# Input chunks in chunk order, and the opening of the first stage reordered, in a four-stage two-layer kernel

**Trace summary.** One profiled execution on the slowest core, in us unless ns is written; L12 is line 12 of the kernel. 1 busy time (PEld: TensorE's weight loads), 2 busy tenths in 40 slices (PEclk: granted clock), 3 DMA queues, 4 the chain that ended last, 5 costly groups with the idle time before them and its releaser, 6 DMA issues.

```text
span 2898.1 us, 35776 instructions; the slowest of 8 cores (2840.0 to 2898.1 us)
## 1 busy us (share of the span) xinstructions
PE 2169.1 (75%) x11570; PEld 1084.9 (37%) x11570; DVE 1117.0 (39%) x1947; ACT 843.6 (29%) x1285; POOL 583.8 (20%) x786
## 2 busy tenths in 40 slices
PE   1667587777778999869889796628587593885887
PEld 1445455445454444324444343213132231222433
DVE  0033344444443222124444343536454441324666
ACT  0133233333332111112222121122344452692222
POOL 1212222222111111013223232322212110000212
PEclk9978778878778999979999898759789797897999
DMA  8819699988657333445586825430311306101111
GB/s 150 164 44 110 94 139 132 117 117 124 95 107 160 110 116 117 149 167 175 185 266 169 231 70 188 136 116 2 131 45 37 117 1 131 59 1 67 59 59 58
DMA packets 102180, 326.99 MB, mean 113 GB/s; under 512 B 36098, under 2 KB 53250, under 8 KB 93442
## 3 DMA queue, kind: packets, MB, share of 16 engines
q0 software_dynamic: 35296, 182.01, 32.4%
q1 hardware_dynamic: 66706, 142.72, 15.7%
HBM read 575.56 MB, written 131.33 MB: 244 GB/s over the span
## 4 chain that ended last, share of the span: by engine, by line
PE 55%; DMA 12%; DVE 12%; issue 7%; ACT 4%; another core or an unknown queue 3%; POOL 3%; SPq 1%; POOLq 1%; DVEq 0%; ACTq 0%
PE psm L1219 8%; PE psm L574 5%; PE psx L1219 5%; PE psm L1178 4%; PE psm L1186 4%; PE psx L1200 3%; DMA m_w<-w2b,m_widx 3%; PE psx L1758 3%; PE psm L698 3%; PE psr L1717 2%; PE psm L1743 2%; DMA a_den<-a_rcol 2%; DMA a_yb<-ys,slot 2%; PE psm L710 2%
## 5 line engine op out<-in xcount | busy, mean ns | idle before, releaser
L1803 ACT ACTIVATE a_p<-psm,a_negb 128x1024 bf16<-128x1024 f32 (+1 forms) x320 | 299.9, 986 | 305.6 <-PE psm L1743 303.3
L1219 PE MATMUL psm<-m_w,m_xT 128*128 128x512 bf16 x1248 | 281.7, 384 | 10.2 <-DMA m_w<-w1b,m_widx 6.3
L1758 PE MATMUL psx<-a_p,a_v 128*65 128x512 bf16 (+3 forms) x640 | 185.0, 373 | 95.1 <-DVE a_p L1896 53.1
L1219 PE MATMUL psx<-m_w,m_hT 128*128 128x512 bf16 x624 | 149.7, 395 | 51.2 <-ACT m_hT L1286 38.0
L1219 PEld LDWEIGHTS psm<-m_w,m_xT 128*128 128x128 bf16 x1248 | 123.3, 99 | 162.3 <-issue 19.1
L1282 ACT ACTIVATE m_h<-m_hb 128x512 bf16<-128x512 f32 x78 | 48.9, 629 | 309.8 <-DVE m_hb L1405 301.2
L1743 PE MATMUL psm<-a_qt,a_kt 64*128 64x512 bf16 (+3 forms) x640 | 120.0, 370 | 20.1 <-ACT a_p L1803 17.1
L801 ACT CAST d_PT<-psm 128x512 bf16<-128x512 f32 x96 | 57.0, 594 | 262.8 <-PE psm L608 262.8
L1200 PE MATMUL psx<-m_w,m_zh 128*128 128x512 bf16 x512 | 113.3, 383 | 16.8 <-DVE m_xz L1394 12.0
L1178 PE MATMUL psm<-xb,m_w 128*128 128x512 bf16 x512 | 124.0, 386 | 0.8 <-ACTq L326 0.8
L1186 PE MATMUL psm<-xb,m_w 128*128 128x512 bf16 x512 | 121.5, 380 | 0.0
(11 more groups left out here) (302 smaller groups left out, 3972.1 us busy)
## 6 DMA issues: line engine op xcount, KB each, us to landing
ys<-m_yt SPq DMA_DIRECT2D x39, 512.0 KB
w1b<-w1T POOLq DMA_DIRECT2D x8, 2048.0 KB, 30.5
w3b<-w3T POOLq DMA_DIRECT2D x8, 2048.0 KB, 30.8
w2b<-w2T POOLq DMA_DIRECT2D x8, 2048.0 KB, 30.8
xs<-c_zero SPq DMA_DIRECT2D x39, 256.0 KB, 22.4
m_xg<-xs SPq DMA_DIRECT2D x39, 256.0 KB
d_xf<-xin SPq DMA_DIRECT2D x16, 512.0 KB, 4.8
d_xtk<-xtok SPq DMA_DIRECT2D x16, 512.0 KB, 5.2
```

Of the source, the lines that this page charges most:

```text
L1219: i = t.matmul(bank[half][:], xT[:, d, :], w[:, d * D + half * 512:d * D + half * 512 + 512], start=d == 0, stop=d == ND - 1)
L1758: i = t.matmul(k.psx[hi][0:65, c0:512], q.V65[kb][:, h * 65:h * 65 + 65], q.P[s % 4][:, hi, c0:512], start=kb == 0, stop=kb == 4 * qc + 3)
L1803: i = s.activation(q.P[n % 4][:, :, c0:512], k.sp[n % 2][:, :, c0:512], AF.Exp, bias=q.negb[qc % 2][:, hp:hp + 1], scale=0.125)
```

**Starting point.**

| | us |
|---|---|
| median of 3 runs | 2908.38 (2903.18 to 3061.3) |
| profiled execution, its own time | 2899.68 |
| its span (slowest core, core 7) | 2898.1 |
| spans of the 8 cores | 2840.0 to 2898.1, granted clock 0.869 to 0.877 |
| PE busy | 2169.1 (75%) |
| DVE busy | 1117.0 (39%) |
| ACT busy | 843.6 (29%) |
| POOL busy | 583.8 (20%) |
| software DMA queue q0 | 182.01 MB, 32.4% of 16 engines |
| hardware DMA queue q1 | 142.72 MB, 15.7% of 16 engines |
| chain that ended last | PE 55%, DMA 12%, DVE 12%, issue 7% |

**Computes.**

```python
q, k = _l2norm(split(x @ Wq)), _l2norm(split(x @ Wk))     # H = 4 heads of 256
v = split(x @ Wv)
beta = sigmoid(x @ Wbeta)                                  # [B, H, N]
# per token: err = (v - k.S) * beta;  S = S + k (x) err;  o = q.S
o = o * rsqrt(mean(o * o) + eps) * g_norm
x = layernorm(x + o.reshape(B, N, H * Dv) @ Wo)
# then: x = layernorm(x + mixture of 8 experts, top 2, + shared expert)
#       x = layernorm(x + causal attention);  x = layernorm(x + gated channel mix)
```

**Patch.** The input is stored chunk by chunk in DRAM (each partition's 1024 floats of a chunk contiguous) instead of as the transpose of the whole. Chunks 2 and 3 get buffers of their own, borrowed from `a.r`. `bslot` is loaded ahead of chunk 0; PE does the beta of chunks 0 to 3 before it waits for the tables; the weight loads are issued after the tables and chunks 0 to 3 have landed. The opening casts and does beta for 6 chunks instead of 8, chunks 4 and 5 after the first q projection; in the loop chunk i+8 is handled in iteration i (before i+10), its load is issued an iteration earlier, and its cast comes after `o_scale`. In the opening the q projections and `q_norm2` interleave differently. The 39 zero stores go out three per iteration from iteration 0.

```diff
--- before.py
+++ after.py
@@ -130,7 +130,7 @@
     nc = c.nc
     k = Box()
     c.inp = {}
-    for nm, shp, dt in [("xin", [D, NTOK], F32), ("xtok", [NTOK, D], F32)] + CONSTS + WEIGHTS:
+    for nm, shp, dt in [("xin", [NT * 128, D], F32), ("xtok", [NTOK, D], F32)] + CONSTS + WEIGHTS:
         c.inp[nm] = nc.dram_tensor(nm, shp, dt, kind="ExternalInput").ap()
     c.out = nc.dram_tensor("out", [NTOK, D], F32, kind="ExternalOutput").ap()
     SB = c.SB
@@ -190,6 +190,7 @@
     a.oto = SB("d_oto", [128, D], BF16)
     a.OT = [SB(f"d_OT{i}", [128, 8, 128], BF16) for i in range(2)]
     a.r = [SB(f"d_r{i}", [128, D], F32) for i in range(2)]
+    a.xf += [r[:].rearrange("p (n t) -> p n t", n=ND) for r in a.r]
     a.xtk = SB("d_xtk", [128, D], F32)
     a.xT = SB("d_xT", [128, 8, 128], F32)
     a.gws = SB("d_gws", [128, 64], F32)
@@ -348,35 +349,44 @@
 
 def x_chunk(i):
 
-    return i + 10 if i + 10 < NT else None
+    return i + 8 if i + 8 < NT else None
+
+
+def x_home(ch):
+
+    return ch if ch in (2, 3) else ch % 2
+
+
+def x_last(ch):
+
+    return ch - 4 if ch in (4, 5) else ch - 2
 
 
 def l0a_sp(c, k, y):
     a = k.a
-    xin = c.inp["xin"].rearrange("(n p) t -> p n t", p=128)
-
     def load_x(ch):
-        if ch >= 2:
-            c.sig("l0_x_cast").wait_ge(y, ch - 2)
-            c.sig("l0_beta_full").wait_ge(y, ch - 2)
-        c.sig(f"ld_xf{ch % 2}").then_inc(
-            y.dma_start(out=a.xf[ch % 2][:], in_=xin[:, :, ch * 128:(ch + 1) * 128]), ch, by=16)
-
+        if ch >= 4:
+            c.sig("l0_x_cast").wait_ge(y, x_last(ch))
+            c.sig("l0_beta_full").wait_ge(y, x_last(ch))
+        c.sig(f"ld_xf{x_home(ch)}").then_inc(
+            y.dma_start(out=a.xf[x_home(ch)][:], in_=c.inp["xin"][ch * 128:(ch + 1) * 128, :].rearrange("p (n t) -> p n t", n=ND)), ch, by=16)
+
+    c.sig("ld_bslot").then_inc(y.dma_start(out=a.bslot[:], in_=c.inp["dwbeta"]), 0, by=16)
     load_x(0)
-    for dst, nm in ((a.bslot, "dwbeta"), (k.id_f, "c_id_f"), (a.id_bf, "c_id_bf"), (a.sl, "c_sl"),
+    for dst, nm in ((k.id_f, "c_id_f"), (a.id_bf, "c_id_bf"), (a.sl, "c_sl"),
                     (a.su, "c_su"), (a.ui, "c_ui"), (a.gnb, "dgnb"), (a.gws, "gwT")):
         c.sig("ld_const").then_inc(y.dma_start(out=dst[:], in_=c.inp[nm]), "all", by=16)
-    for ch in range(1, 8):
+    for ch in range(1, 7):
         load_x(ch)
-    for b in range(NB):
-        c.sig("z_rows").then_inc(y.dma_start(out=k.xs[b * 128:(b + 1) * 128, :], in_=c.inp["c_zero"]), "all", by=16)
     for i in iters():
-        if x_chunk(i) is not None:
-            load_x(x_chunk(i))
+        if x_chunk(i + 1) is not None:
+            load_x(x_chunk(i + 1))
         if 0 <= i < NT:
             if i >= 1:
                 c.sig("l0_d_res").wait_ge(y, i - 1, 1)
             c.sig("ld_xtk").then_inc(y.dma_start(out=a.xtk[:], in_=c.inp["xtok"][i * 128:(i + 1) * 128, :]), i, by=16)
+            for b in range(3 * i, min(3 * i + 3, NB)):
+                c.sig("z_rows").then_inc(y.dma_start(out=k.xs[b * 128:(b + 1) * 128, :], in_=c.inp["c_zero"]), "all", by=16)
         e = i - 2
         if 0 <= e < NT:
             c.sig("l0_d_x1").wait_ge(y, e)
@@ -385,12 +395,9 @@
 
 def l0a_pool(c, k, g):
     a = k.a
-    for slot, nm in ((a.wq, "dwq"), (a.wk, "dwk"), (a.wv, "dwv"), (a.wo, "dwo")):
-        c.sig("ld_" + nm).then_inc(g.dma_start(out=slot[:], in_=c.inp[nm]), 0, by=16)
-
     def cast_x(ch):
-        c.sig(f"ld_xf{ch % 2}").wait_ge(g, ch)
-        c.sig("l0_x_cast").then_inc(g.tensor_copy(k.xball[:, :, ch * 128:(ch + 1) * 128], a.xf[ch % 2][:]), ch)
+        c.sig(f"ld_xf{x_home(ch)}").wait_ge(g, ch)
+        c.sig("l0_x_cast").then_inc(g.tensor_copy(k.xball[:, :, ch * 128:(ch + 1) * 128], a.xf[x_home(ch)][:]), ch)
 
     def square_q(gr, n):
         c.sig("l0_q_evac").wait_ge(g, gr, n)
@@ -450,18 +457,30 @@
         rows = slice(e * 128, (e + 1) * 128)
         c.sig(f"cast_w{n % 2}").then_inc(g.dma_start(out=dst[rows, :], in_=c.inp[nm][rows, :]), n, by=16)
 
-    for ch in range(8):
-        cast_x(ch)
+    cast_x(0)
+    cast_x(1)
+
+    c.sig("ld_const").wait_ge(g, "all")
+    c.sig("ld_xf2").wait_ge(g, 2)
+    c.sig("ld_xf3").wait_ge(g, 3)
+    for slot, nm in ((a.wq, "dwq"), (a.wk, "dwk"), (a.wv, "dwv"), (a.wo, "dwo")):
+        c.sig("ld_" + nm).then_inc(g.dma_start(out=slot[:], in_=c.inp[nm]), 0, by=16)
+    cast_x(2)
+    cast_x(3)
+    for ch in range(4):
         rootbeta(ch)
     for n in range(8):
         square_q(0, n)
+    for ch in range(4, 6):
+        cast_x(ch)
+        rootbeta(ch)
     for i in iters():
         if i + 2 < NT:
             k_scale(i + 2)
+        if 0 <= i < NT:
+            o_scale(i)
         if x_chunk(i) is not None:
             cast_x(x_chunk(i))
-        if 0 <= i < NT:
-            o_scale(i)
         e = i - 2
         if 0 <= e < NT:
 
@@ -503,18 +522,21 @@
     G, Z, Pk, C, Tb = k.ps[0:2], k.ps[2:4], k.psr, k.psx, k.pst
 
     def beta(ch):
-        c.sig(f"ld_xf{ch % 2}").wait_ge(t, ch)
+        c.sig(f"ld_xf{x_home(ch)}").wait_ge(t, ch)
         if ch > 0:
             c.sig("l0_b_sig").wait_ge(t, ch - 1)
-        if ch >= 8:
-            i = ch - 10
+        if ch == 4:
+            c.sig("l0_q_evac").wait_ge(t, 0, 7)
+            c.sig("l0_qn").wait_ge(t, 0, 3)
+        if ch >= 6:
+            i = ch - 8
             if 0 <= i - 1 < NT:
                 c.sig("l0_d_res").wait_ge(t, i - 1, 1)
             if q_step(i) is not None:
                 c.sig("l0_qn").wait_ge(t, *((q_step(i)[0], q_step(i)[1])))
             c.sig("l0_v_norm").wait_ge(t, i + 2, 1)
         for d in range(ND):
-            ins = t.matmul(G[1][:, 0:4], a.xf[ch % 2][:, d, :], a.bslot[:, d * 4:(d + 1) * 4], start=d == 0, stop=d == ND - 1)
+            ins = t.matmul(G[1][:, 0:4], a.xf[x_home(ch)][:, d, :], a.bslot[:, d * 4:(d + 1) * 4], start=d == 0, stop=d == ND - 1)
         c.sig("l0_beta_full").then_inc(ins, ch)
 
     def q_proj(gr, n):
@@ -537,7 +559,7 @@
             if half == 1 and e > 0:
                 c.sig("l0_lg").wait_ge(t, e - 1)
             elif half == 1:
-                c.sig("l0_b_sig").wait_ge(t, 11)
+                c.sig("l0_b_sig").wait_ge(t, x_chunk(1))
             for n in range(4):
                 f = half * 4 + n
                 ins = t.transpose(G[half][:, n * 128:(n + 1) * 128], a.r[e % 2][:, f * 128:(f + 1) * 128], k.id_f[:])
@@ -559,7 +581,7 @@
                 c.sig("l0_t_evac").wait_ge(t, i - 2, half)
             elif ch == 0:
                 c.sig("l0_q_evac").wait_ge(t, 0, 6 + half)
-                c.sig("l0_qn").wait_ge(t, 0, 3)
+                c.sig("l0_b_sig").wait_ge(t, 5)
             else:
                 c.sig("l0_v_norm").wait_ge(t, ch - 1, half)
                 if q_step(i - 1) is not None:
@@ -569,7 +591,7 @@
                 if i - 2 >= 0:
                     c.sig("l0_d_res").wait_ge(t, i - 2, half)
                 if half == 1:
-                    c.sig("l0_b_sig").wait_ge(t, i + 9)
+                    c.sig("l0_b_sig").wait_ge(t, x_chunk(i - 1))
             for d in range(ND):
                 ins = t.matmul(G[half][:], k.xball[:, d, ch * 128:(ch + 1) * 128],
                                src[:, d * D + half * 512:d * D + half * 512 + 512], start=d == 0, stop=d == ND - 1)
@@ -710,21 +732,24 @@
             ins = t.matmul(G[1][:, 0:8], a.xT[:, d, :], a.gws[:, d * 8:(d + 1) * 8], start=d == 0, stop=d == ND - 1)
         c.sig("l0_gate").then_inc(ins, e)
 
+    c.sig("ld_bslot").wait_ge(t, 0)
+    for ch in range(4):
+        beta(ch)
     c.sig("ld_const").wait_ge(t, "all")
-    for ch in range(8):
-        beta(ch)
     c.sig("ld_dwq").wait_ge(t, 0)
     c.sig("l0_x_cast").wait_ge(t, 3)
-    c.sig("l0_b_sig").wait_ge(t, 7)
+    c.sig("l0_b_sig").wait_ge(t, 3)
     c.sig("l0_ones").wait_ge(t, 0)
     for n in range(8):
         if n >= 2:
             c.sig("l0_q_evac").wait_ge(t, 0, n - 2)
-        if n >= 3:
-            c.sig("l0_qn").wait_ge(t, 0, (n - 3) // 2)
+        if n >= 3 and n % 2 == 1:
+            q_norm2(0, n // 2 - 1)
+            c.sig("l0_qn").wait_ge(t, 0, n // 2 - 1)
         q_proj(0, n)
-        if n % 2 == 1:
-            q_norm2(0, n // 2)
+    q_norm2(0, 3)
+    for ch in range(4, 6):
+        beta(ch)
 
     for i in iters():
         ch, b, r, e = i + 2, i + 1, i, i - 1
@@ -2281,7 +2308,8 @@
             "muk": np.ascontiguousarray(inputs["L1_ffn_mu_k"].reshape(8, 128).T),
         })
     for b in range(N_CORES):
-        m = {"xin": np.ascontiguousarray(x[b].T), "xtok": x[b]}
+        xin = x[b].reshape(NT, 128, ND, 128).transpose(0, 3, 2, 1).reshape(NT * 128, D)
+        m = {"xin": np.ascontiguousarray(xin), "xtok": x[b]}
         m.update(consts)
         m.update(stage_w)
         maps.append(m)
```

**Outcome.** Faster: a run takes 1.3% less time than it did.

The kernel became 1.3% faster: the ratio to the kernel before is 0.987 (95% interval 0.9832 to 0.9908), some 38 us of 2903, where 88 us were forecast. The profiled execution took 2861.39 us.

A forecast was written before the change was run, and what follows sets the result against it. The prediction took the opening as bound by DMA order and loop iterations as set by compute. Its terms, 53 + 58 - 8 - 15 = 88 us less than 2908.4, gave about 2820; it predicted 2818 us, range 2785 to 2852.

The forecast's parts named there:

- The opening: Start of the first stage, bound by DMA order: q projection near 30 us, first k projection at 68, gaining 53 us.
- The wait for chunk 8: In the loop, POOL's 25.1 us wait for a chunk load behind the 39 zero stores; nearly all should go.
- two beta groups: PE work moved from the opening into the loop, by 3.54 us a group; costs 8 us.
- The wait for chunk 12: In the loop, POOL's 35.7 us wait, put down to two weight casts; nearly all should go.
- both waits: POOL's loop waits for chunks 8 and 12; earlier loads and a cast behind `o_scale` should regain 58 us.
- 40 to 60 us of DMA work: Estimated work of the zero stores, moved from an idle stretch into loop iterations at a DMA share of 0.90.
- Charging 15 us for it: Loop cost allowed for POOL blocking on weight casts that run late once the zero stores move in; no more.
- compute sets an iteration: Loop claim, from PE busy 0.79 at DMA share 0.90 and 0.72 at 0.70; reason for charging only 15 us.
- The other side: DMA queues saturate, 12 cast iterations grow 5 us or more, chunks late: gives back 60 us, 2865 us; within 2%, chance 0.11.

**Why the prediction was right in direction and wrong in size.**

The main cause: the change took 58 us out of the opening, as forecast, and put 10 MB of zero stores (39 stores of 256 KB that the next stage needs) into loop iterations in which the DMA engines also rewrite the expert weights (two "weight casts" of 2048 KB an iteration). Nine of these iterations took 433.2 us instead of 389.5, and 35 to 37 of these 43.7 us are the zero stores: with the bytes of the zero stores out of them and all else as changed, the nine took 396.0 to 398.6 us. With the zero stores issued after the last weight cast the whole kernel took 2828 us, 0.9705 of the kernel before and within the forecast range of 2785 to 2852 us; as changed it is 0.987. Beside this, a wait that was to go stayed, which is another 26 us of the miss. All stretches below are of core 5; the start of `k_scale(ch)`, a small POOL instruction of each chunk, marks the iterations.

- The opening. Forecast: q projection near 30 us, first k projection at 68, a gain of 53 us. Measured: 34.4 us, 62.8 us, and `k_scale(0)` at 70.6 instead of 128.4, 57.7 us. Right, and the trace fits the reason given, that the small tables no longer queue with the weights: the last of them landed at 59.4 us before, and all had landed by 15.96 us after. The new layout of the input and the new order of the loads were not run apart.
- The wait for chunk 8, 25 us, should go, and two beta groups, 8 us, come into the loop: net 17. Measured: 16.1 us over the first four iterations. Right.
- The wait for chunk 12, 36 us, should nearly go (33 of the 58 us forecast for both waits) because the load is a full iteration ahead and the cast stands behind `o_scale`. Wrong, by 26 us. That stretch of two iterations fell only from 117.8 to 111.1 us, in the mean of the eight cores not at all, and the wait moved to chunk 11, whose load took 83.7 us to land. The step that failed took a wait that looked like a load issued too late for a lack of notice. The weight casts of the first iterations make it: with the casts begun four iterations later that iteration took 45.7 us instead of 66.5. The trace fits a backlog. Each cast passes through each DMA engine as four packets of 4.8 us, so the two casts of an iteration take some 38 us, the three zero stores 3 and SP's other transfers 4 (estimates from the packet record). POOL issued the first three pairs at 145.7, 182.6 and 222.9 us, 37 and 40 us apart, so some 13 us of work were owed by the third, and in the window of 146 to 235 us the DMA share (mean busy share of the 16 DMA engines, the number before the last) is 1.00:

```profile
146.00:235.00 89.00, 70.22 (x523) 47.08 (x521) 36.58 (x64) 32.19 (x81) 25.11 (x40) 0.87 1.00 124
```

  The debt is paid at whichever load comes. In the mean of the cores that iteration took 64.7 us, with the zero stores after the casts 52.7, with them ahead of the loop 50.9, with them in place but of 16 KB 58.1. The count does not give all sizes: in the kernel before it gives some 5 us, which is what two cores lost there, and the other six lost 25.
- The cost of the zero stores. 40 to 60 us of DMA work was sized well: by the packet record the 39 stores took 59 us of each DMA engine where they stood before, and they take some 42 at the 1.08 us of a packet in the loop. Charging 15 us for it was the costly mistake: the nine iterations lost 43.7, 29 us more. The reason given was that compute sets an iteration, read from PE busy 0.79 at a DMA share of 0.90 and 0.72 at 0.70. Compute did set it: where the casts began later, the iterations without one still took 46 us. But the conclusion, that the DMA engines' idle time would take most of the new work, failed. A share of 0.90 left about 4 us an iteration, more than the 3.1 us that the packets of three zero stores take (27.5 us of each engine over the nine), and still the work was paid in full. The runs, nine iterations each: 389.5 us before, 433.2 after, 428.8 in the kernel before with only the zero stores moved, 430.5 with them behind the `x1` store, 398.4 with them after the casts, 398.6 with them ahead of the loop, 396.0 with them left in place but cut to a sixteenth of their bytes. So bytes added during the casts make all but 6.5 to 9 us of the growth; for this rest no run names a cause.
- The other side was named with its mechanism (queues saturate, iterations grow by 5 us, chunks arrive late again) at 2865 us, which is the measured time. It was written as a corner case and deserved most of the weight: a DMA share of 0.90, and 40 to 60 us of work to be added over 13 iterations of 44 us, were both in the rows read before the run.

In sum: 57.7 + 16.1 + 6.8 - 43.7 = 36.9 us at the last chunk, against 53 + 58 - 8 - 15 = 88.

That the losers differ from run to run (stores, chunk loads, casts) fits how the two queues share the engines. In the packet record of the trace after, around 385 us, a cast moves in packets of 32 KB that take 4.8 us each; the three zero stores get through as one 16 KB packet per DMA engine at a time, 6 and then about 10 us apart, and the `x1` store issued behind them then gets its 4 KB packets one per engine every 4 to 6 us until the casts end, when the rest go through within some 4 us. The Trainium skill, page "DMA: Bandwidth & Descriptors", section "Queues, rings and completion order", says that each DMA engine goes round the queues that have work and switches only at packet boundaries. The trace agrees as to turns: between 404 and 421 us each DMA engine takes one 4 KB packet of the store for each 32 KB packet of a cast. But by turns alone zero stores of 16 packets should cost alike whether a packet holds 16 KB or 1 KB, and the run with small zero stores shows that the loop's time goes by bytes. Turns set who waits; the amount of work sets how long.

What stays open: why the idle share of the DMA engines could not be used. The packets of the zero stores themselves make 27.5 of the 35 to 37 us. One reason can be read in the kernel before, but was not tested: POOL waits in order for the late chunk and only then issues its next casts (at 325.1 us, the pair before at 257.3 and 259.2), so that the DMA engines showed a share of 0.70 from 264 to 335 us. What the meeting with the casts, which also move DRAM to DRAM, adds cannot be read from the casts' own packets: over the nine iterations they took 4.8 us with the zero stores and 4.0 to 4.2 without in the changed kernel, but 4.2 with and 4.6 without in the kernel before.

**What to carry to other kernels.**

Before work is moved out of an idle stretch, add up the DMA time of the iterations that shall take it, and do not count the idle share of the DMA engines as room: here, at a share of 0.90, the added work was paid in full and more, though the waits listed before the change named mostly compute. A transfer that arrives late once near the start of a loop with background traffic can be a backlog and not a late issue; here, issuing it earlier only named another victim. Put deferrable stores behind the last heavy background transfer, but look first at what loads the next stage starts there: the zero stores put behind the last cast cost some 17 us there on core 5 and saved 35 in the loop, while the weight casts begun four iterations later made the kernel 60 to 70 us slower.

**What the runs showed of the hardware that was not expected.**

- A 512 KB load on SP's queue landed in 3.4 us at best and in 83.7 us behind one 512 KB load and three 256 KB stores of the same queue, with 2048 KB casts running on POOL's queue.
- Beside the casts, three 256 KB DRAM-to-DRAM stores an iteration lengthened an iteration by 3.3 to 4.4 us, 1.1 to 1.5 us a store (29.5 us over 27 stores in the kernel after and 39.7 in the kernel before with the zero stores in its loop, means of the cores). With each cut to 16 KB in the same place the nine iterations took 396.0 us, no longer than with none (398.4 us).
- Beside the casts each DMA engine took one 4 KB packet of SP's queue per cast packet of 4.8 us, and one of 16 KB per one or two of them.
- The `x1` stores reached a median landing of 52.4 us where the casts met the loads of the next stage; it was 6.0 us in the kernel before.
